# New stage orders for five engines in a four-layer kernel with biased attention

### Which function is being tuned?

```python
# layer 0: attention with 16 heads of 16, additive bias and mask, then a feed-forward net
x = _ln(src) * (1.0 + scale) + shift
q, k, v = heads(x @ Wq + bq), heads(x @ Wk + bk), heads(x @ Wv + bv)
scores = einsum('bhqd,bhkd->bhqk', q / 4, k) + attention_bias
probs = softmax(where(src_mask, -inf, scores))
x = x + (merge(einsum('bhqk,bhkd->bhqd', probs, v)) @ Wo + bo)
x = x + _gelu2((_ln(x) * g2 + beta2) @ W1 + b1) @ W2 + b2
# layer 1: an expert net chosen by expert_idx: gelu(x @ Wi[e] + bi[e]) @ Wo[e] + bo[e], residual, layer norm
# layer 2: silu(scale * _layer_norm(x) + shift) @ W_in + b_in, the same again with W_out, residual
# layer 3: down_W, gelu, expert_W[idx], domain_emb, up_W, residual, layer norm
```

### What does the change do?

The kernel's computation, tiles and instructions stay. `SCHEDULE` has a new order on all five engines, and `LATER` changes: `l_cols2` on SP loses its shift by one iteration, `rb` on DVE gains one (it stands in the last slot of the iteration before). On SP, `stack0` moves from slot 11 to slot 8 and `stack1` from 12 to 13, with `l_cols2`, `l_ep` and `l_woe` ahead of them. On DVE, `k` stands ahead of `u2` in slot 10, and `q` in slot 8 in place of 6. On POOL, `k` moves from slot 12 to 11 and stands ahead of `u2`.

```diff
@@ -45,94 +45,94 @@
 
 SCHEDULE = {
     "SP": [
-        ["l_xin", "l_wi", "l_bias"],
-        ["l_cols", "l_ep"],
+        ["l_xin", "l_bias"],
+        ["l_cols", "w_end"],
         ["l_bias"],
-        ["w_end"],
-        ["l_bias", "l_l3"],
-        ["l_mask"],
-        ["l_bias"],
-        ["w_bias", "l_bo"],
+        ["l_wi", "l_cols2"],
+        ["l_mask", "l_bias"],
+        ["l_l3", "w_bias", "l_bo"],
+        ["l_bias", "w_mid"],
+        ["l_ep", "l_woe"],
+        ["l_bias", "stack0"],
+        [],
         ["l_bias"],
         [],
-        ["l_bias", "l_cols2"],
-        ["stack0", "w_mid"],
-        ["l_bias", "l_woe", "stack1", "l_rows"],
+        ["l_bias"],
+        ["stack1", "l_rows"],
+        ["l_bias", "l_out"],
         [],
-        ["l_bias"],
-        ["l_out"],
     ],
     "PE": [
-        ["next", "pv2", "pv3", "rb", "turn"],
-        ["next", "h0", "turn", "wo", "h1"],
-        ["turn", "h2", "next"],
-        ["next", "h3", "tr2", "turn"],
-        ["next", "trp", "pv0", "f0", "f1", "turn"],
-        ["next", "f2", "turn", "q"],
-        ["next", "tr4", "turn", "f3"],
-        ["next", "k", "turn"],
+        ["pv2", "rb", "pv3", "turn", "next"],
+        ["next", "wo", "turn", "h0"],
+        ["next", "h1", "turn", "h2"],
+        ["turn", "next", "tr2", "h3"],
+        ["next", "trp", "turn", "f0", "f1", "pv0"],
+        ["next", "c1", "turn", "f2", "tr4", "q"],
+        ["turn", "f3", "next"],
+        ["next", "turn", "c2", "k"],
         ["next", "st1", "g0", "g1", "turn"],
-        ["next", "g2", "win", "g3", "turn"],
-        ["next", "st2", "pv1", "turn"],
-        ["next", "tr3", "c1", "v", "e0", "turn"],
-        ["wout", "e1", "next", "turn"],
-        ["next", "down", "e2", "turn"],
-        ["next", "exp", "e3", "turn"],
-        ["c2", "tr5", "up", "b1", "c3", "next", "turn"],
+        ["next", "g2", "win", "turn", "g3", "pv1", "st2"],
+        ["turn", "tr3", "next"],
+        ["next", "v", "b1", "e0", "turn", "wout", "e1"],
+        ["down", "next", "turn"],
+        ["next", "e2", "turn", "exp"],
+        ["next", "e3", "turn"],
+        ["tr5", "c3", "up", "next", "turn"],
     ],
     "ACT": [
+        ["rb", "next"],
         ["next"],
-        ["rb", "next"],
+        ["next"],
         ["next", "tr2"],
-        ["next"],
-        ["trp", "next", "f1"],
-        ["next"],
-        ["next", "q", "tr4"],
+        ["trp", "next"],
+        ["f1", "next"],
+        ["tr4", "next", "c1", "q"],
         ["f3", "next"],
         ["next"],
-        ["u1", "next", "win", "k"],
-        ["next"],
-        ["tr3", "u2", "next"],
-        ["next", "e1", "down"],
-        ["next", "exp"],
-        ["next", "e3"],
-        ["c1", "next", "c2"],
+        ["u1", "next"],
+        ["win", "k", "next"],
+        ["tr3", "u2", "c2", "next"],
+        ["next", "e1"],
+        ["down", "next"],
+        ["exp", "next"],
+        ["e3", "next"],
     ],
     "DVE": [
-        ["c0", "vpad", "turn", "rb", "next"],
-        ["turn", "next", "wo", "h1"],
-        ["turn", "lnp", "n2", "next"],
-        ["np", "turn", "tr2", "next"],
-        ["h3", "split_qkv", "trp", "next", "turn", "ne"],
-        ["next", "turn"],
-        ["next", "turn", "s1", "q"],
+        ["c0", "turn", "next"],
+        ["next", "turn", "wo"],
+        ["next", "lnp", "turn", "h1", "n2", "vpad", "np"],
+        ["turn", "split_qkv", "tr2", "next"],
+        ["h3", "trp", "turn", "next"],
+        ["ne", "next", "turn", "s1"],
+        ["turn", "next"],
         ["next", "turn", "u1"],
-        ["g1", "next", "turn"],
-        ["next", "s2", "g3", "turn", "u2"],
-        ["turn", "k", "next"],
+        ["q", "next", "turn"],
+        ["next", "g1", "turn", "s2"],
+        ["k", "g3", "split_w1", "u2", "turn", "next"],
         ["next", "turn"],
         ["wout", "next", "turn"],
         ["next", "turn"],
-        ["next", "rinv", "turn", "split_w1", "up"],
-        ["turn", "next", "c3", "nf"],
+        ["next", "rinv", "turn", "up", "c3"],
+        ["turn", "next", "nf", "rb"],
     ],
     "POOL": [
         ["next"],
-        ["next", "resid", "wo"],
+        ["next", "wo", "resid"],
         ["lnp", "next"],
+        ["next"],
         ["next"],
         ["next", "h3"],
         ["trp", "next"],
-        ["u1", "next"],
-        ["next", "q"],
         ["next"],
+        ["next", "u1"],
         ["next"],
+        ["next", "q", "down"],
+        ["next", "k", "u2"],
         ["next"],
-        ["next"],
-        ["u2", "k", "next"],
-        ["g3", "next"],
-        ["down", "wout", "next"],
-        ["next", "up", "nf"],
+        ["next", "g3"],
+        ["wout", "next"],
+        ["up", "next", "nf"],
     ],
 }
 PHASE = {
@@ -148,7 +148,7 @@
 PHASE_OF = {stage: phase for phase, stages in PHASE.items() for stage in stages}
 LAG = {"pre": -1, "att": 0, "mid": 1, "end": 2}
 ONCE = {"start": -1, "once": 0}
-LATER = {"SP": {"l_wi": 1, "l_cols2": -1, "l_rows": -1}, "PE": {"pv2": 1, "h0": 1}, "ACT": {}, "DVE": {}, "POOL": {}}
+LATER = {"SP": {"l_wi": 1, "l_rows": -1}, "PE": {"pv2": 1, "h0": 1}, "ACT": {}, "DVE": {"rb": -1}, "POOL": {}}
 
 TWO_PI = 2.0 * math.pi
 PI_1 = 6.28125
```

### What did one profiled run look like?

How to read it: one execution, slowest core, us unless ns; L and a number is a source line. 1 busy time by engine, 2 the same in 40 slices (tenths; PEclk the granted TensorE clock), 3 DMA queues, 4 the chain that set the end, 5 groups by cost and what they waited for, 6 DMA issues and landing times.

```text
span 1150.3 us, 24481 instructions
## 1 busy us (share of the span) xinstructions
PE 993.6 (86%) x6556; PEld 848.0 (74%) x6556; DVE 748.2 (65%) x2331; ACT 754.5 (66%) x1795; POOL 636.2 (55%) x630
## 2 busy tenths in 40 slices
PE   4468788899898989899898999898998999889864
PEld 3358678788787878788787878787887878777752
DVE  4363648686675858586776768486866757675432
ACT  1261575868587786768586877868685878777331
POOL 2480453755655665766556656667666566654122
PEclk9995899999999999999999999999999999999986
DMA  4568354563736454554638364545647374541110
GB/s 141 120 198 242 107 133 130 145 187 115 216 96 162 148 136 137 141 165 126 203 101 217 93 169 134 139 133 137 191 120 208 101 177 133 149 152 37 54 49 9
DMA packets 162426, 159.62 MB, mean 139 GB/s; under 512 B 22284, under 2 KB 155316, under 8 KB 162388
## 3 DMA queue, kind: packets, MB, share of 16 engines
q1 hardware_dynamic: 162388, 159.17, 48.6%
HBM read 121.27 MB, written 4.24 MB: 109 GB/s over the span
## 4 chain that ended last, share of the span: by engine, by line
PE 27%; ACT 19%; issue 17%; DVE 13%; SPq 10%; POOL 6%; DMA 6%; DVEq 1%; ACTq 0%; POOLq 0%
SPq L385 10%; PE mid_ps L540 7%; PE mid_ps L677 6%; ACT probs L840 4%; ACT L813 4%; ACT L840 3%; PE pt_ps L535 3%; PE ctx_ps L624 3%; ACT hT L813 3%; DMA k_pad<-k_lo 3%; POOL bias L1232 2%; DVE xn L1092 2%; ACT z L813 2%; DMA x_in<-in_x 1%; DVE probsT L1064 1%
## 5 line engine op out<-in xcount | busy, mean ns | idle before, releaser
L1232 POOL TENSOR_TENSOR bias<-bias,mask_add 128x512 f32<-128x512 f32 x256 | 327.0, 1299 | 33.3 <-DMA bias<-in_fside 29.9
L840 ACT ACTIVATE probs<-bias,nmax 128x256 f32<-128x256 f32 x512 | 255.0, 500 | 83.5 <-DVE nmax L1052 82.2
L1052 DVE CUSTOM_DVE_ANT_0 bias<-sc_ps,bias 128x256 f32<-128x256 f32 x512 | 193.8, 418 | 89.2 <-PE sc_ps L598 83.8
L1064 DVE COPY probsT<-pt_ps 128x512 f32<-128x512 f32 x256 | 175.4, 685 | 83.6 <-PE pt_ps L535 82.7
L598 PE MATMUL sc_ps<-k_pad,q_stack 128*128 128x256 f32 x512 | 125.5, 333 | 59.9 <-DMA k_pad<-k_lo 54.4
L535 PE MATMUL pt_ps<-ident,probs 128*128 128x128 f32 x1024 | 159.0, 279 | 7.5 <-DVE probsT L1064 6.0
L535 PEld LDWEIGHTS pt_ps<-ident,probs 128*128 128x128 f32 x1024 | 124.2, 144 | 29.4 <-ACT probs L840 7.1
L540 PE MATMUL mid_ps<-x3T,wi 128*128 128x256 f32 x512 | 134.6, 410 | 2.7 <-ACT x3T L813 2.0
L598 PEld LDWEIGHTS sc_ps<-k_pad,q_stack 128*128 128x128 f32 x512 | 82.5, 197 | 66.5 <-issue 51.8
L813 ACT ACT_TABLE_LOAD x95 | 121.9, 1283 | 9.5 <-DVE u L1180 7.0
L677 PE MATMUL mid_ps<-w,hT 128*128 128x256 f32 x512 | 119.5, 382 | 3.1 <-ACT hT L813 2.2
(11 more groups left out here) (183 smaller groups left out, 2018.5 us busy)
## 6 DMA issues: line engine op xcount, KB each, us to landing
bias<-in_fside SPq DMA_DIRECT2D x128, 512.0 KB, 4.6
wi<-in_Wi SPq DMA_DIRECT2D x16, 1024.0 KB, 6.2
woe<-in_Woe SPq DMA_DIRECT2D x16, 1024.0 KB, 8.3
q_stack<-q_hi SPq DMA_DIRECT2D x64, 128.0 KB, 3.2
q_stack<-q_lo SPq DMA_DIRECT2D x64, 128.0 KB, 3.8
k_pad<-k_hi SPq DMA_DIRECT2D x128, 64.0 KB, 3.5
k_pad<-k_lo SPq DMA_DIRECT2D x128, 64.0 KB, 3.1
x_in<-in_x SPq DMA_DIRECT2D x16, 256.0 KB, 3.4
```

Source lines behind the costliest of these rows:

```text
L840: act.activation(probs[:, h % 4, t, :], bias[:, h // 2 % RING, h % 2, t, :], ACT.Exp, bias=nmax[:, h % 4, t:t + 1], scale=-1.0, accum_out= ...
L1052: dve.tensor_tensor_reduce(b, sc_ps[h % 2][:, t, :], b, -1.0, BIG, ALU.add, ALU.min, nmax[:, h % 4, t:t + 1]).then_inc(s["maxed"], 1)
L1064: dve.tensor_copy(probsT[:, slot % (2 * QUADS)], pt_ps[:]).then_inc(s["turned_sb"], 1)
L1232: pool.tensor_tensor(b, b, mask_add[:], ALU.add).then_inc(s["masked"], 1)
```

### How fast was the old version?

| what | value |
|---|---|
| time, median of 3 runs | 1146.54 us (1145.89 to 1152.81) |
| the profiled execution's own time | 1151.88 us |
| its span | 1150.3 us |
| PE busy | 993.6 us (86%) |
| ACT busy | 754.5 us (66%) |
| DVE busy | 748.2 us (65%) |
| POOL busy | 636.2 us (55%) |
| chain that ended last, by engine | PE 27%, ACT 19%, issue 17%, DVE 13%, SPq 10%, POOL 6%, DMA 6% |
| largest line of SPq in it | L385, 10% |

### What was expected?

TensorE was taken to bound the kernel, busy 993.6 of 1150.3 us. Stack waits of 54.4 us plus 16 x 1.7 us made an 82 us ceiling; two thirds, 54 us, were counted, giving 1093 us, range 1060 to 1138.

### What happened to the run time?

New time over old: 0.9371, so faster.

The kernel after takes 1076.73 us (median of 4 runs, 1072.55 to 1077.45), the kernel before 1146.76 us (1145.89 to 1152.81): a ratio of the means of 0.9371, 95% interval 0.9331 to 0.9411; the medians lie 70.0 us apart. The profiled execution after took 1072.55 us with a span of 1070.7; the two spans lie 79.6 us apart, because the profiled execution of before was near the slow end of its runs and that of after is the fastest.

A forecast was written before the change was run, and what follows sets the result against it.

The forecast's parts named there:

- one mechanism: TensorE's wait for the last copy into the stacks: 54.4 us in 16 waits, to be taken away, with slow matmuls behind it.
- the 54 that were forecast: Whole kernel: the saving in us counted, two thirds of the 82 us ceiling.
- the stacks come in time: Copies into the stacks: should land some 4 us earlier, against 3.4 us of mean wait on TensorE.
- Two causes in a row: Ahead of the stack copies: l_cols2 on SP costs about 1.4 us; k's low part came late, behind layer 2's second normalisation.
- The slow matmuls behind the wait: On TensorE after the stack wait: eight matmuls took 3.40 us, later 1.73; some of 1.7 us a sequence should come back.
- The mis-sized term: Whole kernel: only two thirds of the 82 us ceiling counted, 54 us, since five reordered engines will have new waits.
- ceiling of 82 us: Whole kernel: the most to win, 54.4 us of stack waits plus 16 x 1.7 us of slow matmuls.
- new waits: On the five reordered engines: waits of their own expected, such as u2 behind k; no separate size given.
- u2 behind k: On DVE and POOL: named as an example of a new wait after k moves ahead; no size given.
- the prediction's own two terms: On TensorE: the stack waits, 54.4 us, and the slow matmuls behind them, 1.7 us in each of 16 sequences.
- The rival of the prediction: q's later split on DVE and POOL holds up qkf and ACT: 2 us net loss a sequence, 1178 us; slower, chance 0.13.

### Why was the prediction right?

The prediction was 1093 us, in a range of 1060 to 1138, by one mechanism: the copies of q and k into the stacks land too late, PE waits for them once a sequence, and then runs its next matmuls slowly. Measured were 1076.73 us, a ratio of 0.9371. The mechanism holds and is the main cause, but that the size came out near is luck in part: the two edits that it rests on brought 45.5 us by themselves, less than the 54 that were forecast, and the other orders, from which a loss was expected, brought the rest of the 70.0 us.

**Main cause: the stacks come in time.** With SP's new list and k ahead of u2 put into the kernel before, and PE's and ACT's orders left as they were, the ratio is 0.9603: 3.97 of the 6.29%, or 45.5 us of 1146.8. PE's wait for the stacks, 54.4 us in 16 waits before, is 16.9 us in two waits with these edits and 8.8 in one in the kernel after.

**Two causes in a row, and each alone is worth little.** The prediction said that l_cols2, the load on SP that waits for z, cost about 1.4 us a sequence beyond k, and that k's low part stood behind layer 2's second normalisation (u2). With SP's list alone the ratio was 0.9855, a saving of 1.45%; with k's order alone it was 1.0088, a loss of 0.88%, since SP still stood at l_cols2 (k_lo ready at 530.29 us, first copy at 535.69). Together they save 3.97%: k's order is worth 2.52% once SP does not block.

**The slow matmuls behind the wait.** The prediction counted up to 1.7 us a sequence. The kernel before around one such wait; a row is a stretch and its length, busy us and instructions of PE, PEld, DVE, ACT and POOL, then the granted clock, the DMA share and GB/s, and the first row is the wait itself:

```profile
356.00:359.20 3.20, 0.47 (x5) 0.23 (x3) 0.69 (x1) 1.48 (x5) 2.22 (x2) 1.00 0.33 105
359.20:364.00 4.80, 4.76 (x18) 3.86 (x19) 1.56 (x6) 3.75 (x9) 0.00 (x0) 0.64 0.86 259
364.00:370.00 6.00, 5.91 (x62) 4.38 (x60) 5.24 (x18) 4.62 (x12) 2.25 (x4) 1.00 1.00 195
```

PE was busy for 0.47 of 3.20 us, then the clock was 0.64 on average over 4.80 us, between full speed (2.4 GHz) and half (1.2 GHz), and then full again; eight matmuls took 3.40 us in that stretch and 1.73 later, a factor of 1.97. The Trainium skill, page "TensorE: Matmul & The Clock Gate", section "Part 1: The HAM clock gate", lists two states of this clock, 2.4 GHz when busy and 1.2 GHz when idle or cold; the factor agrees. Over three steady periods the clock was 0.98 before and is 1.00 after, and PE's busy time fell by 1.1 us a sequence with as many matmuls: two thirds of the 1.7 that were counted as the most. The rest was never there to win, because the clock did not fall behind every wait. Two stretches of about one sequence in the kernel before, in the same columns; the first begins at the end of a stack wait of 2.70 us (over at 423.19), the second at the end of one of 2.74 us (over at 486.08):

```profile
422.00:486.00 64.00, 57.97 (x402) 49.85 (x402) 45.71 (x142) 47.34 (x112) 39.89 (x40) 1.00 0.52 150
486.00:550.00 64.00, 59.37 (x402) 51.03 (x402) 45.81 (x142) 47.56 (x112) 39.65 (x39) 0.97 0.53 147
```

Of the fourteen waits from the third sequence on (2.5 to 3.8 us each), nine were followed by 5 us at a granted clock of 0.66 to 0.68 and five by 5 us at 1.00. Why five were spared stays open.

**The mis-sized term: a third of the ceiling of 82 us was held back for new waits.** The ceiling was the 54.4 us of stack waits and 1.7 us of slow matmuls in each of 16 sequences. It was too high: the wait of the first sequence (8.8 us) stayed in every run, and the clock did not fall behind every wait. In the kernel after the two terms bring 45.6 us less of stack wait and 18.8 us less of PE's busy time, together 64.4 of the 79.6 us by which the spans of the two profiled executions differ. But the held-back third was wrong in sign. New waits there are, as POOL's for the bias loads (29.9 us before, 55.3 after), but they cost PE nothing: its wait for z, where u2 behind k would show, went from 11.2 to 8.0 us over the span, and PE's idle time other than for the stacks fell by 15.2 us (60.8 - 45.6).

**What the prediction did not count.** First, where the one-time products of the conditioning and of the shifted bias stand. Before, three of them (c2, b1 and c3) stood in one block on PE, 90.3 to 111.8 us, behind the stack wait of the second sequence. With c1, c2 and b1 moved to earlier slots, in addition to SP's new list and k ahead of u2 (c3 stays in its slot), the ratio goes from 0.9603 to 0.9497, some 12 us; in the traces the third sequence comes 11 us earlier, and the steady period stays at 59.5 us. The spans differ by 13.1 us, and that is the prediction's own two terms at the start: the second sequence's stack wait goes (16.9 us in two waits become 10.1 in one), and PE is busy for 6.3 us less. Second, about 1.3% that no run takes apart (0.9497 to 0.9371; the two intervals almost touch): the period goes from 59.5 to 58.8 us, 8 us over twelve steady periods. The traces show where PE waits less (for xn 15.6 us over the span without these orders, 6.7 with them; for g_mv 12.1 and 6.2) and also where it waits more (for the probabilities' transposes on DVE 10.9 and 19.9). Which of the moved stages brings the shorter period stays open.

**The rival of the prediction did not come.** It had q's split, moved later on DVE and POOL, hold up the buffer for k and with it ACT: 1178 us. In the kernel after, POOL ends q_lo at 369.82 us and ACT comes to k's projection at 372.56, after z and y, which set it; there is no such wait.

**The orders lean on each other.** The kernel after with SP's old list is slower than the kernel before (ratio 1.0804), and so it is with one load alone, l_ep, put back into slot 1 of SP's list (1.0442). l_ep waits for x4T, and 17.4 us of SP's time go by with the bias loads behind it; POOL then masks late, makes the inverse root late, and PE waits 96.1 us for z (8.0 in the kernel after). In the kernel before SP waited as long for x4T (196.9 us over the span) and POOL waited 29.9 us for the bias. Why the old orders bear it was not tried. The Trainium skill, page "DMA: Bandwidth & Descriptors", section "Anatomy of one DMA — SWDGE (gpsimd) path", which is about DMAs that GpSimd issues, says that a wait for a semaphore is done by the sequencer that issues the DMA and not by the DMA engines. SP's gap of 17.4 us with the bias loads behind it agrees, for loads that SP issues.

### What carries over to other kernels?

When an in-order engine waits for data once in every iteration, follow the chain back through all its gates before counting one of them: here two gates stood in a row, and opening only one was worth 1.45% or -0.88%, both 3.97%. On a queue that only issues loads, put first what is ready, and look for the stage whose semaphore comes late in the iteration: all loads behind it wait too. And look at the first iterations by themselves: here one-time work that stood behind a wait of the busiest engine was worth 1% when it moved ahead of it.

### What did the runs show of the hardware?

A short wait of TensorE can cost more than itself: after 2.8 us of idleness the granted clock averaged 0.64 for the next 4.8 us. It did so behind nine of fourteen such waits of the kernel before and not behind the other five. With SP's new list alone the steady waits were 1.6 us, and the clock stayed at 1.00 in the steady stretch. The start of the program shows both speeds with 32 matmuls of 16 columns. In the kernel before, c2 took 6.85 us behind the stack wait of 6.38 us. In the kernel after it took 3.64 us, where the nearest wait ahead of it was 0.40 us, but c3, in the same form, took 6.85 us there too, in a stretch with a wait of 2.62 us and three of 0.45:

```profile
70.51 3.64 PE L540 MATMUL mid_ps<-u,woe 128*128 128x16 f32 x32
...
94.56 6.85 PE L540 MATMUL mid_ps<-u,wi 128*128 128x16 f32 x32
```

And the twelve copies into the stacks take longer to issue than one of them takes to land: they hold SP's queue for 7.7 us, at 0.59 us each and a short gap between them, where a k_pad<-k_lo copy of 64 KB lands 2.4 us (the least) to 3.1 us (the median) after its issue.
